# Graph attention: node scores fetched as three bf16 parts in one pass

**Trace summary.** How to read it: one execution, slowest core, us unless ns; L and a number is a source line. 1 busy time by engine, 2 the same in 40 slices (tenths; PEclk the granted TensorE clock), 3 DMA queues, 4 the chain that set the end, 5 groups by cost and what they waited for, 6 DMA issues and landing times. The chain is left out here.

```text
span 6624.3 us, 72583 instructions
## 1 busy us (share of the span) xinstructions
PE 4769.5 (72%) x19644; PEld 2978.8 (45%) x19645; DVE 3106.0 (47%) x7409; ACT 1275.3 (19%) x3197; POOL 3299.8 (50%) x3664
## 2 busy tenths in 40 slices
PE   5285767676775757777996889599999578566665
PEld 1023434444452431112884778466665343344454
DVE  5293433343352455565997111356667442333522
ACT  2281000200021221221223222223332121000021
POOL 3506767376625246663662555366660121666424
PEclk6596877888786865555998999799999689778777
DMA  4003333233321025655553555344441234333246
GB/s 178 26 1 93 93 91 91 63 92 93 92 41 46 17 92 184 184 185 152 160 160 95 192 174 172 92 101 107 107 107 27 82 118 137 92 92 92 59 146 177
DMA packets 495621, 712.34 MB, mean 108 GB/s; under 512 B 235007, under 2 KB 360319, under 8 KB 494911
## 3 DMA queue, kind: packets, MB, share of 16 engines
q0 software_dynamic: 134240, 340.23, 18.9%
q1 hardware_dynamic: 357840, 365.02, 18.0%
q10 hardware_dynamic: 3216, 3.28, 0.1%
HBM read 533.04 MB, written 175.23 MB: 107 GB/s over the span
## 5 line engine op out<-in xcount | busy, mean ns | idle before, releaser
L818 PE MATMUL ps<-zerow,zerob 128*128 128x440 bf16 x2640 | 803.9, 390 | 641.7 <-issue 347.5
L848 DVE TENSOR_TENSOR wide<-wide,ps 128x256 f32 x1320 | 555.6, 421 | 1220.1 <-PE ps L821 487.4
L806 POOL DMA_INDIRECT wide<-table,src x880 | 880.0, 1000 | 388.3 <-issue 212.8
L821 PE MATMUL ps<-wide 128*128 128x256 f32 x2640 | 900.3, 425 | 18.9 <-DMA wide<-table,src 8.2
L818 PEld LDWEIGHTS ps<-zerow,zerob 128*128 128x128 bf16 x2640 | 247.0, 103 | 972.4 <-issue 515.2
L821 PEld LDWEIGHTS ps<-wide 128*128 128x128 f32 x2640 | 564.6, 217 | 190.6 <-issue 53.4
L806 POOL DMA_INDIRECT wide<-table_rel,rel x440 | 434.2, 987 | 407.3 <-ACTq L97 210.6
L2923 POOL DMA_INDIRECT work<-table,work x440 | 439.2, 998 | 253.0 <-issue 122.0
L1695 POOL DMA_INDIRECT wide<-table_gat,src x440 | 428.0, 973 | 216.6 <-issue 139.0
L1789 DVE TENSOR_REDUCE work<-ps 128x8 f32<-128x1024 f32 x220 | 262.4, 1220 | 206.9 <-DMA rec<-normed,record 123.6
L1864 POOL TENSOR_TENSOR wide<-wide,work 128x1024 f32<-128x1024 f32 x110 | 222.4, 2022 | 209.8 <-ACT work L1848 209.8
(11 more groups left out here) (546 smaller groups left out, 8516.5 us busy)
## 6 DMA issues: line engine op xcount, KB each, us to landing
edge_rows<-wide SPq DMA_DIRECT2D x110, 532.0 KB
wide<-edge_rows SPq DMA_DIRECT2D x110, 532.0 KB
normed<-in_L_ffn_W SPq DMA_DIRECT2D x42, 1024.0 KB
table_rel<-wide SPq DMA_DIRECT2D x25, 1024.0 KB
wide<-in_L_ffn_expert_w SPq DMA_DIRECT2D x90, 256.0 KB
rec<-work SPq DMA_DIRECT2D x27, 544.0 KB, 16.3
normed_T<-in_L_ffn_W SPq DMA_DIRECT2D x14, 1024.0 KB
rows_out<-work SPq DMA_DIRECT2D x112, 128.0 KB
```

The costliest lines, as they stand in the source:

```text
L806: nc.gpsimd.indirect_dma_start(rows[:, w % RT, :], None, table, bass.IndirectOffsetOnAxis(ap=index[:, w:w + 1], axis=0)).then_inc(gathered ...
L818: nc.tensor.matmul(m.PS[:, w % (2 * Q), 0:WT], m.zerob[:, 0:P], m.zerow[:, 0:WT], start=True, stop=True)
L821: nc.tensor.matmul(m.PS[:, w % (2 * Q), 0:D], S[:, w % RT, :], rows[:, w % RT, :], start=True, stop=True).then_inc(summed, 1)
L848: v.tensor_tensor(at, at, m.PS[:, s, 0:D], ALU.add).then_inc(added, 1)
```

**Starting point.**

| what | before |
|---|---|
| time, median of 3 runs | 6620.54 us (6600.4 to 6626.57) |
| profiled execution, its own time | 6625.95 us |
| profiled execution, span | 6624.3 us |
| mean granted TensorE clock | 0.797 |
| TensorE matmul busy | 4769.5 us (72%) |
| VectorE busy | 3106.0 us (47%) |
| ScalarE busy | 1275.3 us (19%) |
| GpSimd busy | 3299.8 us (50%) |

**Task.**

```python
h = (x @ W).reshape(N, H, C)
a_s = jnp.einsum('nhc,hc->nh', h, att_src)
a_d = jnp.einsum('nhc,hc->nh', h, att_dst)
e = a_s[src] + a_d[dst]
e = jnp.where(e > 0, e, NEG_SLOPE * e)
m = jax.ops.segment_max(e, dst, num_segments=N)
p = jnp.exp(e - m[dst])
denom = jax.ops.segment_sum(p, dst, num_segments=N)
alpha = p / (denom[dst] + 1e-16)
msg = h[src] * alpha[:, :, None]
agg = jax.ops.segment_sum(msg, dst, num_segments=N)
```

**Change tried.**

`node` is split once into three bf16 parts whose sum is the float32 value. ScalarE casts the one-hots to bf16 (a new step, five quads ahead), TensorE transposes them in bf16 and fetches 24 columns in one bf16 pass, and VectorE sums the three parts from PSUM into `joined`, in SBUF, from which the exponent steps read.

```diff
...
 
 
     with Stage(nc) as st:
-        names = ("dstep", "ready", "own_diffed", "own_expd", "selfed", "hot", "turned", "tcopied",
+        names = ("dstep", "ready", "own_diffed", "own_expd", "selfed", "hot", "cast", "turned", "tcopied",
                  "scored", "taken", "estep", "diffed", "expd", "weighted", "summed", "added")
-        (dstep, ready, own_diffed, own_expd, selfed, hot, turned, tcopied, scored, taken, estep, diffed,
+        (dstep, ready, own_diffed, own_expd, selfed, hot, cast, turned, tcopied, scored, taken, estep, diffed,
          expd, weighted, summed, added) = (st.sem(s) for s in names)
         R, RT = 8, 4
         came = st.sems("came", R)
         S = view(m.WS, 0, R * Q, P)
-        ST = view(m.WS, R * Q * P, RT * Q, P)
-        o = (R + RT) * Q * P
+        ST = view(m.WS, R * Q * P, RT * Q * P // 2).bitcast(BF16).rearrange("p (s e) -> p s e", e=P)
+        o = (R + RT // 2) * Q * P
+        Sb = view(m.WS, o, 2 * Q * P // 2).bitcast(BF16).rearrange("p (s e) -> p s e", e=P)
+        o += Q * P
+        parts = view(m.WS, o, NT * 12).bitcast(BF16).rearrange("p (t k c) -> p t k c", t=NT, k=3)
+        o += NT * 12
+        apart = view(m.WS, o, NT, 8)
+        o += NT * 8
+        joined = view(m.WS, o, 2, Q, 8)
+        o += 2 * Q * 8
         e, lk, p = (view(m.WS, o + (1 + k * H) * R * Q, R * Q, H) for k in range(3))
         own = view(m.WS, o + (1 + 3 * H) * R * Q, NT, H)
         rows = view(high, 0, R * Q, RG)
+        by_part = parts.rearrange("p t k c -> p t (k c)")
         block = st.block()
 
         @block.sync
...
 
         @block.scalar
         def _(act):
+            def casts(j, u, r):
+                act.wait_ge(hot, j + 1)
+                if j >= 2:
+                    act.wait_ge(turned, j - 1)
+                nc.scalar.copy(Sb[:, u % 2 * Q:(u % 2 + 1) * Q, :], S[:, u * Q:(u + 1) * Q, :]).then_inc(cast, 1)
+
             def turned_hots(j, u, r):
                 k = u % RT
                 act.wait_ge(turned, j + 1)
-                nc.scalar.copy(ST[:, k * Q:(k + 1) * Q, :], m.PS[:, u % 2, :].rearrange("p (s e) -> p s e", s=Q)
+                nc.scalar.copy(ST[:, k * Q:(k + 1) * Q, :],
+                               m.PS[:, u % 2, 0:Q * P // 2].bitcast(BF16).rearrange("p (s e) -> p s e", s=Q)
                                ).then_inc(tcopied, 1)
 
             def numerators(j, u, r):
...
             act.sem_inc(tcopied, 2)
             act.wait_ge(own_diffed, 1)
             nc.scalar.activation(own, own, ACT.Exp).then_inc(own_expd, 1)
-            written_out(R, (4, turned_hots), (2, numerators))
+            written_out(R, (5, casts), (4, turned_hots), (2, numerators))
 
         @block.gpsimd
         def _(pool):
...
             te = nc.tensor
 
             def turn_hots(j, u, r):
-                pe.wait_ge(hot, j + 1)
+                pe.wait_ge(cast, j + 1)
                 pe.wait_ge(tcopied, j + 1)
                 for s in range(Q):
-                    mm = te.transpose(m.PS[:, u % 2, s * P:(s + 1) * P], S[:, u * Q + s, :], m.ident[:])
+                    mm = te.transpose(m.PS[:, u % 2, s * P // 2:(s + 1) * P // 2].bitcast(BF16),
+                                      Sb[:, u % 2 * Q + s, :], m.identb[:])
                 mm.then_inc(turned, 1)
 
             def scores(j, u, r):
...
                 pe.wait_ge(tcopied, j + 3)
                 pe.wait_ge(taken, j + 1)
                 for s in range(Q):
-                    mm = te.matmul(m.PS[:, 2 + u % 2, s * 8:(s + 1) * 8], ST[:, u % RT * Q + s, :],
-                                   tile_at(node, tiles[s], 0, 8), start=True, stop=True)
+                    mm = te.matmul(m.PS[:, 2 + u % 2, s * 24:(s + 1) * 24], ST[:, u % RT * Q + s, :],
+                                   tile_at(by_part, tiles[s], 0, 24), start=True, stop=True)
                 mm.then_inc(scored, 1)
 
             def sums(j, u, r):
...
 
             c.step(v.tensor_tensor(best, best, node[:, :, 0:H], ALU.add))
             c.step(v.scalar_tensor_tensor(node[:, :, H:2 * H], best, 0.2, best, ALU.mult, ALU.max))
+            c.step(v.tensor_copy(parts[:, :, 0, :], node))
+            c.step(v.tensor_tensor(apart, node, parts[:, :, 0, :], ALU.subtract))
+            c.step(v.tensor_copy(parts[:, :, 1, :], apart))
+            v.tensor_tensor(parts[:, :, 2, :], apart, parts[:, :, 1, :], ALU.subtract)
 
             dve.wait_ge(selfed, 16)
             c.step(v.tensor_tensor(best, m.AGG[:, :, D:RW], node[:, :, 0:H], ALU.add))
...
 
                 def step(j, u, r):
                     k = slice(u * Q, (u + 1) * Q)
-                    sc = m.PS[:, 2 + u % 2, 0:Q * 8].rearrange("p (s c) -> p s c", s=Q)
+                    sc = joined[:, u % 2]
+                    if n < 0:
+                        dve.wait_ge(scored, j + 1)
+                        v.reduce_sum(sc, m.PS[:, 2 + u % 2, 0:Q * 24].rearrange("p (s k c) -> p s c k", s=Q, k=3), AX
+                                     ).then_inc(taken, 1)
                     if n == 0:
                         dve.wait_ge(came[u], r * 16 + 16)
-                        dve.wait_ge(scored, j + 1)
+                        dve.wait_ge(taken, j + 3)
                         v.tensor_tensor(e[:, k], rows[:, k, D:RW], sc[:, :, 0:H], ALU.add).then_inc(estep, 1)
                     if n == 1:
                         dve.wait_ge(estep, j * 3 + 1)
...
                     if n == 3:
 
                         dve.wait_ge(estep, j * 3 + 3)
-                        dve.sem_inc(taken, 1)
                         v.tensor_scalar(e[:, k], e[:, k], 0.0, None, ALU.min).then_inc(diffed, 1)
                 return step
 
...
 
             node_tile, tiles = NodeTiles(nc, dve, m.tn1), [None] * Q
             mixed = [f for n in range(4) for f in ((0, add(n)), (2, exponents(n)))]
-            written_out(R, (4, hots), *mixed)
+            written_out(R, (5, hots), (2, exponents(-1)), *mixed)
 
 
     attention_end(nc, m, a)
```

**Effect.** The edit cost 1.0% of the run time.

The changed kernel takes 6681.94 us (median of 10 runs, 6660.7 to 6709.35) against 6618.22 us (10 runs, 6598.47 to 6633.83). The ratio is 1.010, 95% interval 1.0081 to 1.0119: about 64 us slower.

What follows compares the result with a forecast made beforehand. The prediction took a ring of GpSimd's weighing, VectorE's steps and ScalarE's exponential, not TensorE, as the bound. 0.64 us a turn over 110 turns gave 6620 + 70 = 6690, with 0 to 30 us possible for the clock: 6692 us, range 6640 to 6735.

Steps and rivals of the forecast that it cites:

- the ring: Sums walk: GpSimd's weighing, VectorE's L1937 ending with it, two adds, ScalarE's exponential, next weighing; about 3.44 us, without TensorE.
- a VectorE instruction with two SBUF operands waits for the weighing: VectorE beside GpSimd: L1937 took 0.88 us against 0.17 with GpSimd idle; L1934 should now wait too.
- the rival that only the scalar_tensor_tensor: VectorE's exponent steps: a tensor_tensor with two SBUF operands doesn't wait; turn stays 3.44 us, kernel 6620 us; same 0.18.
- VectorE's joining sum and ScalarE's cast of the one-hots: Added work in the walk, claimed free: 0.7 us of slack before L1937, and ScalarE idle over half a turn.
- The prediction's sum: Sums walk: 0.47 and 0.17 us newly behind the weighing's end, 0.64 us a turn, 110 turns, 70 us.
- 0.47 us for one add of a quad's sums to AGG: VectorE's stretch from L1934's end to L1937's start, newly behind the weighing's end: 0.47 us a turn.
- 0.17 us for the scalar_tensor_tensor: VectorE's L1937, newly run after the weighing's end, at its unblocked time: 0.17 us a turn.
- a lower clock of TensorE with less work: TensorE, relieved of work, might see its clock fall at times: 0 to 30 us added.
- what stood above the sum: Forecast 6692 us against the sum's 6690; the one addition named was 0 to 30 us for TensorE's clock.

**Why the prediction was right.**

The main cause of the 64 us is that the joined scores, which VectorE sums from the three bf16 parts, lie in SBUF. In the kernel before, VectorE's add of an edge row's score and the node's score read one operand from SBUF and one from PSUM, and took 0.17 us while GpSimd was weighing rows (multiplying the edge rows by the exponentials). The change lets VectorE write the joined scores to SBUF, and the same add then takes 1.37 us, since it waits for the weighing (2.03 us) to end: in 109 of 110 turns it started inside a weighing and ended 27 to 32 ns after it. What VectorE has written behind the add, up to the exponents that the next weighing needs, then starts only after the weighing, and a turn takes 4.08 us instead of 3.44. With the joined scores alone put back into PSUM the kernel took 6611.16 us, ratio 0.9985 (0.9968 to 1.0003) to before; with nothing but a copy of the scores to SBUF added to the kernel before it took 6683.91 us, ratio 1.0102, as much as the whole change (6681.94 us, 1.010).

Point by point:

- The prediction said that TensorE does not set the turn, and that a ring without it does: weighing on GpSimd, the VectorE step that waits for its end, the exponent steps and adds behind it, the exponential on ScalarE, the next weighing. Right but for the last link. With TensorE's busy time down from 164.65 to 118.77 us in 170 and the scores in PSUM, the turn stayed at 3.44 us: TensorE, busy 97% of the time, was only kept in step. The last link of the ring has two strands, and the prediction named the shorter one. VectorE makes the next one-hots (two SBUF operands, 0.69 us) right behind its last exponent step, and the weighing, which starts 0.27 us before they are done, ends 1.76 us after their end; alone it takes 1.90 us from its start, and would end 0.13 us earlier. So the one-hots, and not the exponential, fix the weighing's end. Both strands hang on the last exponent step, before and after the change, so the sum did not suffer. The sharpest proof of the ring: where neither the add nor the step behind it (scalar_tensor_tensor) had two SBUF operands, because VectorE wrote the add's sum once more, to PSUM, the turn fell to 3.09 us and the kernel to 6583.61 us, with more VectorE instructions than before.
- The prediction said that a VectorE instruction with two SBUF operands waits for the weighing. Right, and the rival that only the scalar_tensor_tensor, the exponent step behind the add, does so fell twice: a tensor_tensor with two SBUF operands waited (1.37 and 1.44 us), and a scalar_tensor_tensor with one operand in PSUM did not (0.17 us inside a weighing). The Trainium skill, SBUF — State Buffer, "Who interferes with whom", has this rule: a VectorE instruction with two SBUF inputs contends with a GpSimd instruction that reads SBUF, one with at most one SBUF input outside the two-port modes does not, and on trn2 tensor_reduce never does. The traces agree with the first two: 1374 ns for the add with both operands in SBUF, 165 ns for the add with one in PSUM, both beside a weighing. The joining reduction took 251 ns there, but it reads PSUM and would be free by the second rule too, so no run here tests the third.
- The prediction put VectorE's joining sum and ScalarE's cast of the one-hots at nothing, as lying in slack. Right: 0.25 us on VectorE and 0.62 us on ScalarE in each turn, and no time in the kernel once the scores were in PSUM.
- The prediction's sum was 0.64 us a turn, 110 turns, 70 us. The size of a turn was right, its split was not. From a weighing's end to the next weighing it is 2.05 us instead of 1.41, which is 0.64. But the prediction took 0.47 us for one add of a quad's sums to AGG that comes to stand behind the wait and 0.17 us for the scalar_tensor_tensor. With that add to AGG put ahead of the waiting instruction the turn fell by 0.32 us only (4.08 to 3.75) and the kernel to 6642.84 us; the other half is the scalar_tensor_tensor with its gaps, which now starts after the wait and no longer ends with it. The walk grew by 65.6 us rather than 70: its weighings lie on average 3.46 us apart in the kernel before ((3516.2 - 3138.7) / 109), not 3.44, and 4.075 in the changed one. The kernel before lost some 2 us in its second turn, which took 5.68 us: TensorE was busy 4.00 us of 4.00 at a granted clock of 0.50, and VectorE waited for it. The changed kernel has no such turn: three of its 109 turns take 4.43 us, and none of the others is over 4.09.
- The prediction allowed 0 to 30 us for a lower clock of TensorE with less work. This did not come. The granted clock was 1.00 in the steady walk with TensorE busy 68% as with 97%, and from 3138 to 3160 us it was 0.95 in the changed kernel against 0.81 before.

The forecast of 6692 us was 10 us too high: about 4 us by the sum (70 against 65.6), 2 us by what stood above the sum (6692 against 6690), 2 us by the time before, 6618.22 us in ten runs where the sum started from 6620, and 2 us because the walk of the one profiled execution grew by 65.6 us and the medians by 64.

**What to carry to other kernels.**

On a page where one engine is busy 97% of a stage, look in the timeline for an instruction of another engine that takes five times its usual time and ends with a neighbour's instruction: it may close a ring, as here, and then the busy engine only follows. Before a value is moved from PSUM to SBUF, or handed over there, see whether its reader then has two SBUF operands and runs beside a GpSimd instruction that reads SBUF; if it must wait, its price is what stands behind it in its engine's order, up to what the neighbour waits for next, and not the length of the wait. Here an operand kept in PSUM, at the price of one more small instruction, brought 6583.61 us, while the work taken from the engine that looked full brought nothing clear of the interval (6611.16 us, ratio 0.9968 to 1.0003).

**What the runs showed of the hardware that was not expected.**

The granted clock did not follow the busy share. In the steady walk of the changed kernel TensorE was busy 68% at a granted clock of 1.00, while the walk of the maxima just before it ran at 0.50 with TensorE busy 76%, in the kernel before (window, columns in the first line):

```profile
core 0: us, PE busy (x) PEld busy (x) DVE busy (x) ACT busy (x) POOL busy (x), PEclk, DMA share, GB/s
...
2900.00:3000.00 100.00, 76.44 (x151) 15.71 (x151) 59.11 (x118) 21.70 (x88) 64.20 (x67) 0.50 0.59 183
```

No run here separates what makes the two differ.

The wait goes both ways: GpSimd's weighing waits for VectorE's one-hot instruction (L128, two SBUF operands) where that one started first. Three weighings of the kernel before:

```profile
3147.12 1.90 POOL L1864 TENSOR_TENSOR wide<-wide,work 128x1024 f32<-128x1024 f32 x1 [3.52 <-ACT work L1848]
...
3150.29 0.68 DVE L128 TENSOR_TENSOR work<-iota,lo 128x512 f32<-128x512 f32 x1
...
3150.71 2.03 POOL L1864 TENSOR_TENSOR wide<-wide,work 128x1024 f32<-128x1024 f32 x1 [1.54 <-ACT work L1848]
...
3478.17 0.69 DVE L128 TENSOR_TENSOR work<-iota,lo 128x512 f32<-128x512 f32 x1
...
3478.47 2.15 POOL L1864 TENSOR_TENSOR wide<-wide,work 128x1024 f32<-128x1024 f32 x1 [1.28 <-ACT work L1848]
```

The first starts after its one-hot instruction is done (3146.02 + 0.68) and takes 1.90 us. The second starts with 0.26 us of it left and takes 2.03, the third with 0.39 left and takes 2.15: what is added to the rest is added to the weighing. In the six traces 633 weighings start inside a one-hot instruction. 631 of them end 1.757 to 1.765 us after its end, with rests from 0.21 to 0.41 us; the other two had 4 and 6 ns left and took 1.90 us. So 0.13 us of each steady turn, about 14 us of the walk by 110 turns, is GpSimd waiting for VectorE. No kernel was run with the one-hot instruction elsewhere in the order, so whether the kernel would gain by it is open.
